# Three LayerNorms moved from VectorE to ScalarE behind centred weights, small products folded, the last pair cut in two, in a decoder stack on one core

**Profile.** The page is one execution under the profiler, slowest core; times in us unless marked ns, Lnnn a source line. Parts: engine busy times, 40 slices in busy tenths (PEclk is TensorE's granted clock), DMA queues, the critical chain, the costliest instruction groups (busy, mean ns, idle before and its releaser), DMA issues.

```text
span 223.8 us, 5460 instructions
## 1 busy us (share of the span) xinstructions
PE 199.3 (89%) x1879; PEld 150.1 (67%) x1879; DVE 191.9 (86%) x516; ACT 133.4 (60%) x257; POOL 83.2 (37%) x124
## 2 busy tenths in 40 slices
PE   7456888979996999999899999899999999999990
PEld 7124256636764677597677978667879779897780
DVE  0699989989999999999999999998979999643444
ACT  0369589985572778787737782669135534563620
POOL 5005309039025043601870264054552043354251
PEclk9995899999999999999999999999999999999998
DMA  6930001010010000000000000000000000000001
GB/s 203 351 101 0 4 0 51 0 47 3 3 48 3 0 21 6 0 4 1 4 0 3 0 3 1 3 0 28 0 3 1 23 3 0 23 3 23 25 25 50
DMA packets 6075, 5.99 MB, mean 27 GB/s; under 512 B 1440, under 2 KB 5408, under 8 KB 6048
## 3 DMA queue, kind: packets, MB, share of 16 engines
q1 hardware_dynamic: 5184, 4.99, 7.0%
q10 hardware_dynamic: 864, 0.65, 0.9%
HBM read 4.58 MB, written 1.05 MB: 25 GB/s over the span
## 4 chain that ended last, share of the span: by engine, by line
PE 46%; DVE 21%; issue 17%; ACT 6%; POOL 5%; DMA 2%; ACTq 1%; POOLq 0%; DVEq 0%
PE psum L326 11%; PE psum L603 6%; PE psum L415 5%; PE psum L557 4%; PE psum L456 3%; PE psum L332 2%; ACT pat L819 2%; DVE x L1320 2%; POOL pat L2046 2%; DMA normw_sw<-in_nw_swap 2%; PE psum L366 2%; PE psum L531 2%; PE psum L521 2%; DVE h L1495 2%; DVE val L1223 1%
## 5 line engine op out<-in xcount | busy, mean ns | idle before, releaser
L2046 POOL TENSOR_SCALAR_AFFINE_SELECT pat<-pat 128x1024 f32<-128x1024 f32 x32 | 37.6, 1189 | 37.5 <-ACT pat L819 37.5
L819 ACT ACTIVATE pat<-psum 128x1024 f32<-128x1024 f32 x32 | 31.5, 1026 | 10.0 <-PE psum L415 10.0
L2009 POOL TENSOR_TENSOR ln_veps<-ln_mv,ln_eps 128x2 f32<-128x2 f32 x32 | 7.2, 228 | 75.4 <-DVE ln_mv L1314 75.2
L2014 POOL TENSOR_TENSOR ln_rstd<-ln_veps,minus_half 128x2 f32<-128x2 f32 x32 | 23.5, 741 | 1.4
L415 PE MATMUL psum<-q_wide,k_t 32*128 32x512 f32 x128 | 19.2, 669 | 4.3 <-ACT pat L819 3.0
L1320 DVE TENSOR_SCALAR x<-y,ln_mv,ln_rstd 128x128 f32<-128x128 f32 x48 | 17.8, 412 | 4.7 <-POOL ln_rstd L2014 4.5
L819 ACT ACTIVATE h<-psum,b_sb 128x256 f32<-128x256 f32 x32 | 12.5, 477 | 11.0 <-PE psum L603 11.0
L326 PEld LDWEIGHTS psum<-values,g 128*128 128x128 f32 x128 | 15.0, 192 | 2.0 <-issue 2.0
L326 PE MATMUL psum<-values,g 128*128 128x128 f32 x128 | 16.0, 278 | 0.0
L603 PE MATMUL psum<-x_t,w_sb 128*128 128x256 f32 x64 | 15.3, 382 | 0.5 <-ACT x_t L819 0.5
L326 PEld LDWEIGHTS psum<-w_sb,h 128*128 128x128 f32 x128 | 15.1, 192 | 1.0 <-issue 0.8
(11 more groups left out here) (130 smaller groups left out, 482.0 us busy)
## 6 DMA issues: line engine op xcount, KB each, us to landing
xt_in<-in_x_t SPq DMA_DIRECT2D x8, 128.0 KB, 3.5
x_in<-in_x SPq DMA_DIRECT2D x8, 128.0 KB, 2.9
out_dram<-x SPq DMA_DIRECT2D x8, 128.0 KB, 1.7
w_sb<-in_w SPq DMA_DIRECT2D x2, 256.0 KB, 3.9
gu_raw<-in_w_gu ACTq DMA_DIRECT2D x1, 384.0 KB, 3.6
keys<-in_keys_t SPq DMA_DIRECT2D x1, 256.0 KB, 4.1
values<-in_vals SPq DMA_DIRECT2D x1, 256.0 KB, 4.4
wqkv<-in_w_qkv_t SPq DMA_DIRECT2D x1, 192.0 KB, 3.7
```

What stands on the lines that cost most here:

```text
L819: return nc.scalar.activation(dst, src, func, **kw)
L2014: pool.tensor_tensor(ln.rstd[:, :], ln.veps[:, :], minus_half[:, :], ALU.pow)\
L2046: pool.affine_select(out=part, in_=part, compare_op=ALU.is_ge, fill=0.0, base=0, pattern=[[0, 2 * HG], [1, P]], channel_multiplier=-1).the ...
```

**Timings so far.**

| | before |
|---|---|
| time, median of three runs | 227.67 us |
| span of the profiled execution, first to last instruction | 223.8 us |
| TensorE busy | 199.3 us (89%) |
| VectorE busy | 191.9 us (86%) |
| ScalarE busy | 133.4 us (60%) |
| GpSimd busy | 83.2 us (37%) |
| shares of the chain that ended last | PE 46%, DVE 21%, issue 17%, ACT 6%, POOL 5%, DMA 2% |

**Computes.**

```python
def _layernorm(x, axis=-1, eps=1e-05):
    m = jnp.mean(x, axis=axis, keepdims=True)
    v = jnp.var(x, axis=axis, keepdims=True)
    return (x - m) / jnp.sqrt(v + eps)
...
    # attention, 16 heads of 8, q and k through RMSNorm and rotary embedding
    scores = jnp.einsum('bqhd,bkhd->bhqk', q, k)
    pattern = jnp.square(scores / D_HEAD) * causal
    z = jnp.einsum('bhqk,bkhd->bqhd', pattern, v).reshape(B, S, D_MODEL)
    return x + z @ Wo.T * SCALE
...
    # first feed-forward: every operand quantised to FP4 in blocks of 16
    h = jax.nn.silu(fp4_linear(x, w_gate)) * fp4_linear(x, w_up)
    return fp4_linear(h, w_down)
...
    # attention over 512 learned tokens
    g = jax.nn.gelu(jnp.einsum('bld,sd->bls', inputs, key_param_tokens), approximate=False)
    w = g / jnp.linalg.norm(g, axis=-1, keepdims=True) * jnp.sqrt(g.shape[-1])
    return jnp.einsum('bls,sv->blv', w, value_param_tokens)
...
    # second feed-forward
    h = jax.nn.gelu(jnp.einsum('bse,eh->bsh', x, w1) + b1, approximate=False)
    return jnp.einsum('bsh,he->bse', h, w2) + b2
...
    x = _layernorm(x + attention(x))
    x = _layernorm(x + fp4_feed_forward(x))
    x = _layernorm(x + token_attention(x))
    return _layernorm(x + feed_forward(x))
```

**Change tried.** The columns of the down projection, of the value tokens, of the second feed-forward's last weight and of its bias have their mean over the 128 model columns taken out once, by a product with a centring matrix (identity minus 1/128). With a centred input the LayerNorms 2, 3 and 4 then need no mean. Each becomes a ScalarE `Square` with an accumulated sum per row (epsilon sits in a 129th column), a power on GpSimd and a scaled `Copy` on ScalarE. LayerNorm 1 stays on VectorE. The mean of squares of the token scores goes through two transposes and a VectorE reduction instead of two small products and a ScalarE copy. The 64-column products of the running state are folded into the eight others, and ScalarE copies the state in three operations. Feature products that the first and the last pair don't use are left out. The rotary tables come in one load and that load and `wqkv` are issued by ScalarE ahead of the other weights; ScalarE runs one small `Gelu` ahead of its first stage. From the output projection on, the last pair is two units of 128 rows, one per batch row. All the orders, and the turns of the banks, are new; they are left out here.

```diff
+UNITS = PAIRS + B - 1
...
+MEAN = float(np.float32(1.0 / np.sqrt(D)))
+CONSTS = 11
+EPS_COLUMN = float(np.sqrt(D * LN_EPS))
...
-        cos = sb("cos", [P, PAIRS, DH])
-        sin = sb("sin", [P, PAIRS, DH])
-        cosw = sb("cosw", [P, PAIRS, DH])
-        sinw = sb("sinw", [P, PAIRS, DH])
-        normw = sb("normw", [P, DH])
-        normw_sw = sb("normw_sw", [P, DH])
+        rope = sb("rope", [P, 2, PAIRS + 1, DH])
+        cosw, sinw = rope[:, 0, 0:PAIRS, :], rope[:, 1, 0:PAIRS, :]
...
+        def pair_of(n):
+
+            return min(n, PAIRS - 1)
+
+        def batches(n):
+
+            return range(B) if n < PAIRS - 1 else range(n - PAIRS + 1, n - PAIRS + 2)
+
+        def wide(n):
+
+            return len(batches(n))
...
                 pe.wait_ge(q_down.step, (u + 1) * QUANT_STEPS)
+                pe.wait_ge(centred, 1)
+                pe.wait_ge(ld["w2"], 32)
                 bank_free(pe, "turn_down", u)
                 for n, first in enumerate(DOWN):
-                    mm = pe.transpose(at("turn_down", u)[:, n * P:(n + 1) * P], down_raw[:, first:first + P], ident[:, :])
-                mm.then_inc(s["turn_down"], 1)
+                    pe.matmul(at("turn_down", u)[:, n * P:(n + 1) * P], down_raw[:, first:first + P], centre[:, :],
+                              start=True, stop=True)
+                pe.matmul(at("turn_down", u)[:, 3 * P:4 * P], b2_raw[:, :], centre[:, :], start=True, stop=True)\
+                  .then_inc(s["turn_down"], 1)
+
+            def centre_rows(stage, u, src):
+                pe.wait_ge(centred, 1)
+                bank_free(pe, stage, u)
+                for n in range(NC):
+                    mm = pe.matmul(at(stage, u)[:, n * D:(n + 1) * D], src[:, n * P:(n + 1) * P], centre[:, :], start=True,
+                                   stop=True)
+                mm.then_inc(s[stage], 1)
+
+            def centre_values(u):
+                pe.wait_ge(ld["vals"], 16)
+                centre_rows("centre_values", u, vals_raw)
+
+            def centre_w2(u):
+                pe.wait_ge(ld["w2"], 32)
+                centre_rows("centre_w2", u, w2_raw)
...
-                def from_last(b):
-                    half = slice(b * NH * HALF, (b + 1) * NH * HALF)
-                    return pe.matmul(rows("z_state", u, b), st[half, STATE_A:STATE_W], last_t[u % 2][half, :], start=(b == 0),
-                                     stop=False, skip_group_check=True)
-
-                from_last(0).then_inc(s["z_first"], 1)
+                for b in range(B):
+                    block_b = STATE_A + b * P
+                    pe.matmul(rows("z_state", u, b), st[:, block_b:block_b + P], last_t[u % 2][:, :], start=(b == 0), stop=False,
+                              skip_group_check=True)
                 for n in range(B * NG):
                     gr = n % NG
-                    pe.matmul(rows("z_state", u, n // NG)[32 * gr:32 * gr + 32, :], st[:, 32 * n:32 * n + 32],
-                              feats_t[u % 2][:, n * P:(n + 1) * P], start=False, stop=False, skip_group_check=True)
-                pe.wait_ge(s["z_first"], u)
-                mm = from_last(1)
+                    mm = pe.matmul(rows("z_state", u, n // NG)[32 * gr:32 * gr + 32, :], st[:, 32 * n:32 * n + 32],
+                                   feats_t[u % 2][:, n * P:(n + 1) * P], start=False, stop=False, skip_group_check=True)
                 mm.then_inc(s["z_state"], 1)
...
-                        pe.matmul(psum[32 * gr:32 * gr + 32, 0, b * P:(b + 1) * P], v_sc[u % 2][:, at_b:at_b + 32],
-                                  feats[u % 2][:, 1, b, gr * P:(gr + 1) * P], start=(u == 0 and b == 0),
-                                  stop=(u == PAIRS - 2), skip_group_check=True)
-                for b in range(B):
-                    half = STATE_A + b * NH * HALF
-                    mm = pe.matmul(psum[:, 0, half:half + NH * HALF], v_sc[u % 2][:, b * P:(b + 1) * P],
-                                   last[u % 2][:, 1, b, :], start=False, stop=(u == PAIRS - 2), skip_group_check=True)
+                        mm = pe.matmul(psum[32 * gr:32 * gr + 32, 0, b * STATE_IN:(b + 1) * STATE_IN],
+                                       v_sc[u % 2][:, at_b:at_b + 32], feats[u % 2][:, 1, b, gr * STATE_IN:(gr + 1) * STATE_IN],
+                                       start=(u == 0 and b == 0), stop=(u == PAIRS - 2), skip_group_check=True)
...
+            def turn_sums(u):
                 pe.wait_ge(s["copy_sums"], u + 1)
-                bank_free(pe, "mean_squares", u)
-                for b in range(B):
-                    mm = pe.matmul(at("mean_squares", u)[:, 2 * b:2 * b + 2], g_sum[:, b * P:(b + 1) * P], mean_of[:, :],
-                                   start=True, stop=True)
-                mm.then_inc(s["mean_squares"], 1)
+                bank_free(pe, "turn_sums", u)
+                transpose_two("turn_sums", u, g_sum.rearrange("p (b c) -> p b c", b=B), wide(u))
...
+            def norm_squares(ln, u, y, dst):
+                act.wait_ge(s[ln.name + "_in"], u + 1)
+                wait(act, ln.name + "_root", u - 1)
+                if u == 0:
+                    act.wait_ge(pool_const, CONSTS)
+                for b in range(wide(u)):
+                    op = act_op(dst[:, b, :], y[:, b, :], ACT.Square, scale=MEAN, accum_out=ln.sums[:, b:b + 1])
+                op.then_inc(s[ln.name + "_squares"], 1)
+
+            def norm_out(ln, u, y, dst):
+                act.wait_ge(s[ln.name + "_root"], u + 1)
+                for b in range(wide(u)):
+                    op = act_op(dst[:, b, 0:D], y[:, b, 0:D], ACT.Copy, scale=ln.rstd[:, b:b + 1])
+                op.then_inc(s[ln.name + "_out"], 1)
+
...
-                act_op(state[u % 2][:, :], at("turn_state", u)[:, 0:STATE_W], ACT.Copy).then_inc(s["copy_state"], 1)
+                if u < 2:
+                    act.wait_ge(pool_const, CONSTS)
+                act_op(state[u % 2][:, 0:STATE_A], at("turn_state", u)[:, 0:STATE_A], ACT.Copy)
+                for b in range(B):
+                    half = slice(b * NH * HALF, (b + 1) * NH * HALF)
+                    op = act_op(state[u % 2][half, STATE_A + b * P:STATE_A + (b + 1) * P], at("turn_state", u)[half, STATE_A:STATE_W],
+                                ACT.Copy)
+                op.then_inc(s["copy_state"], 1)
...
+            act.dma_start(wqkv[:, :], w_qkv_t[:, :]).then_inc(ld["qkv"], 16)
+            act.dma_start(rope[:, :, :, :], rope_t[:, :, :, :]).then_inc(ld["rope"], 16)
...
+            act_op(warm[:, :], minus_half[:, :], ACT.Gelu)
...
-            def norm_sums(ln, u, y):
-                dve.wait_ge(s[ln.name + "_in"], u + 1)
-                for b in range(B):
-                    op = dve.bn_stats(ln.stats[:, b, :], y[:, b * D:(b + 1) * D])
-                op.then_inc(s[ln.name + "_sums"], 1)
-
-            def norm_moments(ln, u):
-                dve.wait_ge(s[ln.name + "_sums"], u + 1)
-                wait(dve, ln.name + "_veps", u - 1)
-                for b in range(B):
-                    op = dve.bn_aggr(ln.mv[:, b, :], ln.stats[:, b, :])
-                op.then_inc(s[ln.name + "_moments"], 1)
-
-            def norm_out(ln, u, y, dst):
-                dve.wait_ge(s[ln.name + "_root"], u + 1)
-                for b in range(B):
-                    op = dve.tensor_scalar(dst[:, b * D:(b + 1) * D], y[:, b * D:(b + 1) * D], ln.mv[:, b, 0:1],
-                                           ln.rstd[:, b:b + 1], ALU.subtract, ALU.mult)
-                op.then_inc(s[ln.name + "_out"], 1)
...
+            def mean_squares(u):
+                dve.wait_ge(s["turn_sums"], u + 1)
+                wait(dve, "g_root", u - 1)
+                dve.tensor_reduce(g_ms[:, 0:wide(u)], by_batch(at("turn_sums", u), u).rearrange("p b (n r) -> p b n r", r=32)[:, :, :, 0],
+                                  AX.X, ALU.add).then_inc(s["mean_squares"], 1)
...
+            for y in (y2, y3, y4):
+                pool.memset(y[:, :, D:D + 1], EPS_COLUMN).then_inc(pool_const, 1)
+            for p in range(2):
+                pool.memset(state[p][:, STATE_A:STATE_Z], 0.0).then_inc(pool_const, 1)
+            pool.wait_ge(pool_const, CONSTS)
+            pool.wait_ge(ld["const"], 48)
+            pool.tensor_scalar(centre[:, :], ident[:, :], -1.0 / D, None, ALU.add).then_inc(centred, 1)
...
-            def norm_veps(ln, u):
-                pool.wait_ge(s[ln.name + "_moments"], u + 1)
-                wait(pool, ln.name + "_root", u - 1)
-                pool.tensor_tensor(ln.veps[:, :], ln.mv[:, :, 1], ln_eps[:, :], ALU.add).then_inc(s[ln.name + "_veps"], 1)
...
             def norm_root(ln, u):
-                pool.wait_ge(s[ln.name + "_veps"], u + 1)
+                pool.wait_ge(s[ln.name + "_squares"], u + 1)
                 wait(pool, ln.name + "_out", u - 1)
-                pool.tensor_tensor(ln.rstd[:, :], ln.veps[:, :], minus_half[:, :], ALU.pow)\
```

(236 more changed lines are left out.)

1465 lines of the change are left out of this document (710 added, 755 removed), and 4 rows, old and new, of the table BANK.

**Predicted.** VectorE and TensorE together were taken to bound the middle, with TensorE the floor once VectorE is relieved. Idle time saved at start (3 us), middle (3) and end (4) plus 1 us of work made 11 us: 216.5 us, range 210 to 223.

**After the run.** Run time went down by 3.2%.

The changed kernel takes 220.88 us, the median of four runs (217.71 to 222.68), beside 226.86 us before (225.91 to 227.77): 6.0 us less. The profiled execution is the one of 222.68 us. The spans of the four, 215.9, 217.5, 220.3 and 220.7 us, go with mean granted TensorE clocks of 0.992, 0.979, 0.968 and 0.964. So this profile shows only 3.1 us of the gain (span 223.8 to 220.7). That the rest lies in the clock at the start is what this order suggests; it is not shown, since the shorter executions have no profile.

The account below looks back on a forecast made before the run.

Parts of the forecast that it names:

- the way to be slower: ScalarE, in three LayerNorm chains and strictly in order, delivers copies and squares late to TensorE: 231 us; slower by over 1% 0.04.
- From 20 to 180 us I give 3 us.: From 20 to 180 us TensorE's idle time shrinks by 3 us, since VectorE no longer holds TensorE up.
- 1 us over the whole span: TensorE's work: centring, transposes and narrower units add roughly what folded state products save, 198 us beside 199.3.
- "3 us" at the start: At the start, the 4.24 us rotary table wait and 1.28 us at ScalarE's first operation largely shorten: 3 us.
- "4 us" at the end: At the end, 6.1 of 14 us are idle; two half units overlap, the last LayerNorm has fewer steps: 4 us.
- 33 us for three LayerNorms: On VectorE, scaled outputs, statistics and aggregation of three LayerNorms were estimated at 33 us, to be taken off it.

**Why the prediction was right, and where its terms were wrong.**

The forecast was 216.5 us within 210 to 223, faster by about 11 us; measured were 220.88 us, faster by 6.0, or by 7.3 by the ratio of 0.9677. The direction held, and so did the main mechanism, that VectorE's relief lets TensorE go on in the middle. The sizes did not: the terms for the start (3 us) and the end (4 us) failed, and the one for the middle (3 us) was too small. In the profiled execution, cut at the third and the last pair's attention output, the middle gave 5.7 us more than forecast, while start and end together gave 12.6 us less. That the sum still lies in the range is in part luck.

**The main cause.** Three LayerNorms were taken off VectorE, in orders that were made for it. With these LayerNorms put back on VectorE and all else left as changed, the kernel took 231.7 us beside 219.3 in the same session and 225.1 for the kernel before. Its middle, from the third to the last pair's attention output, took 100.0 us instead of 92.3; before the change it took 101.0. So the new order with VectorE loaded gains 1.0 us there, and with VectorE relieved 8.7 us. VectorE was busy for 98.7 us of the old middle and is for 84.6 us of the new one. TensorE has no gap left from 140 to 180 us (busy 40.0 of 40, before 38.8).

**The relief didn't pay by itself.** With the same three LayerNorms moved to ScalarE in the old order, their mean and epsilon left out, the kernel took 230.1 us, 2.1% more than before (1.1 to 3.1%). VectorE was 24 us less busy, but TensorE stayed idle for 4.4 us of the middle as before, now in 2.2 us of them for ScalarE, and its busy time there rose from 96.6 to 100.2 us, by an estimate some 3.2 us of it from half clock between 70 and 80 us. At the end VectorE waited for one small root for 16.4 us in total, which waited for a ScalarE copy of two columns. The prediction named late ScalarE work as the way to be slower, at 231 us; here it is seen with one placement in the old order, where the clock and the unfolded products have their part too. The changed kernel takes that copy out of ScalarE's list: a VectorE reduction (160 ns each) feeds the root, and VectorE's wait for the root is 0.7 us. Whether the new order, the folded products or this one entry makes the relief pay was not taken apart.

**"From 20 to 180 us I give 3 us."** The middle was mis-sized: 8.7 us. The prediction looked at idle time only, and TensorE's idle time in the middle did fall by about that much, from 4.4 to 0.9 us. The other 5.2 us are busy time of TensorE, 96.6 to 91.4 us. For TensorE's work the prediction gave 1 us over the whole span, as new products would add what the folded ones save. The folded products took 5.8 instead of 10.0 us in the middle. Over the span the total came out as forecast (199.0 beside 199.3 us) only because TensorE was busy for 3.9 us longer at the start, which goes with the clock, and for 1.0 us longer at the end. With the folded products but VectorE loaded, TensorE was idle for 6.0 us of the middle: the saving only counts once VectorE is relieved.

**"3 us" at the start.** This step failed. The first table load and the wait for the last load of the rotary inputs did leave the chain, and the first rotated pair came 0.7 us earlier (11.7 us beside 12.5). But by the third pair's attention output the profiled changed kernel was 5.9 us behind: TensorE had been busy for 3.9 us longer (52.6 beside 48.7) and idle for 2.0 us longer. The busy part goes with the clock. The granted clock was 0.84 and 0.81 in the first two stretches of 20 us, before 0.94 and 0.89, and a score product of eight instructions took 2.09 us there and 1.07 us later at full clock. TensorE had little to do just before the first drop: from 10 to 15 us it was busy for 1.6 us. The Trainium skill, "TensorE: Matmul & The Clock Gate", section "What's actually happening", says that the throttled state is the default and that activity releases it. The trace agrees in what it can show: after 1.6 busy of 5 us the clock was 0.50 from 15 to 20 us, and after 5 us without a gap it rose to 0.84 from 20 to 25 us; the span itself begins at 1.00. In a kernel with the same operations up to this point the clock was 0.91 and 1.00, and the point was reached 3.8 us sooner, with 4.1 us less busy time. So some 3.8 of the 5.9 us go with the clock; the other 2.1 us, idle time, weren't taken apart. Two more kernels with the same operations at the start came to it at 64.9 and 66.4 us, so part of this loss differs from execution to execution. If middle and end are as in the profile, the gain of 7.3 us by the ratio leaves a start that is about 1.7 us longer, an estimate; either way the 3 us were not gained. Filling ten waits with 47 products of zeros did not save it: 224.5 us, by the ratio 2.9 us more than without them, with half clock still between 20 and 40 us and TensorE busy for 6.7 us more.

**"4 us" at the end.** This step failed too: the end did not get shorter, 60.7 us beside 61.0. The prediction booked the two half units as a gain on the old end, but the new order has a longer end that they only make up for. In the new order with the last pair as one unit and the LayerNorms on VectorE the end took 69.6 us; with the two half units alone 66.3, with the relieved VectorE alone 66.5. As a time, the changed kernel with the last pair as one unit took 225.1 us, by the ratio 5.0 more than with two. Why the new order's end is longer is not shown.

**The engines' loads.** TensorE was forecast at 198 us and has 199.0. ScalarE was forecast at 162 us and has 164.1, in part by luck: its 96 operations took 31.1 us and not 27, and 48 accumulator reads of 9.2 us were not in the sum, but many records overlap, and an engine's total counts an overlap once. VectorE was forecast at 161 us and has 170.4. The 33 us for three LayerNorms were near: put back, their groups take 34.9 us (16.8, 11.8 and 6.3), though VectorE's total rises by only 28.3. Where the other 9 us come from was not taken apart. It did not matter in the second half, where VectorE is no longer what TensorE waits for.

The account by spans is 223.8 + 5.9 - 8.7 - 0.3 = 220.7 us.

**What to carry to other kernels.**

Where two engines are both nearly full and every engine works a fixed list in order, moving work off one of them need not pay by itself: here the same move cost 2.1% in the old order with the old products, and was worth 12 us in the new kernel, where TensorE also had less to do and the lists were made for the move. Before such a move, follow the small operations on the receiving engine that others wait for. Judge the result between two milestones in the middle, with busy and idle time apart: idle time alone showed 3.5 of the 8.7 us here. Book start and end apart.

**What the runs showed that was not expected.**

- An accumulated sum on ScalarE brings an instruction of its own: 48 reads of the accumulator of 191 ns, 9.2 us in all, beside 14.5 us for the 48 squares. Their records overlap: at 101.67 us a square with its read is followed by the next square after 0.29 us, while the square alone is on record with 0.30 us.
- The start of one and the same sequence of operations took 63.9 to 67.7 us to the same point, with half clock in different places. With products of zeros in the waits the half clock left the first 20 us and stayed in the next 20.
- The two parts of the change that were undone cost 12.1 and 5.0 us by the ratio, together more than the 6.2 us that the whole change gained in that session. Undoing a part in orders made for it measures its worth there, not its share of the gain.
